# A short write and a wait on POOL behind each pair of result scatters in a mixture-of-experts tower

### Which function is being tuned?

```python
tidx, tw = _route(x, router_weight, e_bias)          # 4 of 16 experts for each token
g = jnp.einsum('th,eih->tei', x, gate_w)
u = jnp.einsum('th,eih->tei', x, up_w)
h = jax.nn.silu(g) * u
yo = jnp.einsum('tei,ehi->teh', h, down_w)
combine = jnp.zeros((T, E), tw.dtype).at[jnp.arange(T)[:, None], tidx].add(tw)
routed = jnp.einsum('te,teh->th', combine, yo)
shared = _mlp(hidden_states.reshape(-1, H), sh_gate_w, sh_up_w, sh_down_w)
out = routed + shared
```

### What was edited?

Behind the two result scatters of each pair POOL now calls `pause()`, which writes four idle columns and waits for that write; the kernel has the same call behind each of the last sixteen row scatters. Nothing else is changed.

```diff
             for p in range(PAIRS):
                 pool.wait_ge(yidx_done, p + 1)
                 pool.wait_ge(y_done, p + 1)
                 for j in range(2):
                     pool.indirect_dma_start(yr, bass.IndirectOffsetOnAxis(ap=yidx[:, p % YB, j:j + 1], axis=0), ys[:, p % YB, j, :], None,
                                             bounds_check=TOK * TOPK - 1, oob_is_err=False).then_inc(y_out[p % YB], 16)
+                pause()
```

### What does the profiler show before the change?

One profiled execution on the slowest core, in us unless ns is written; L12 is line 12 of the kernel. 1 busy time (PEld: TensorE's weight loads), 2 busy tenths in 40 slices (PEclk: granted clock), 3 DMA queues, 4 the chain that ended last, 5 costly groups with the idle time before them and its releaser, 6 DMA issues.

```text
span 333.9 us, 9337 instructions
## 1 busy us (share of the span) xinstructions
PE 306.4 (92%) x3243; PEld 242.2 (73%) x3243; DVE 204.5 (61%) x705; ACT 187.3 (56%) x377; POOL 175.4 (53%) x229
## 2 busy tenths in 40 slices
PE   3998969999899899999777999999999999999996
PEld 1576657677666566664457989989999999996575
DVE  3335996989687788889533766433333258786161
ACT  1467874668685895344204666665676666753132
POOL 0235001243776555647765657777777657567200
PEclk9999998979969999999979999999999999999999
DMA  7469600000221111212346776786545599991342
GB/s 201 146 196 408 270 4 2 4 0 4 75 93 52 71 69 71 87 50 102 119 144 204 220 235 224 250 253 200 191 158 167 154 374 328 322 333 57 122 179 79
DMA packets 30014, 51.91 MB, mean 155 GB/s; under 512 B 5514, under 2 KB 21135, under 8 KB 29968
## 3 DMA queue, kind: packets, MB, share of 16 engines
q1 hardware_dynamic: 20880, 31.91, 30.2%
q0 software_dynamic: 6912, 17.32, 13.7%
q10 hardware_dynamic: 2176, 2.10, 1.8%
HBM read 29.53 MB, written 23.86 MB: 160 GB/s over the span
## 4 chain that ended last, share of the span: by engine, by line
PE 61%; DVE 11%; ACT 7%; issue 7%; POOL 5%; SPq 4%; DMA 3%; DVEq 1%; POOLq 0%
PE banks L643 17%; PE banks L652 8%; PE banks L449 5%; POOL xs L1318 4%; PE banks L610 4%; PE banks L631 4%; ACT keo L775 4%; PE banks L549 3%; PE banks L462 3%; PE banks L492 3%; PE banks L539 2%; PE banks L676 2%; PE banks L470 2%; PE banks L688 2%; DMA xb<-xs 2%
## 5 line engine op out<-in xcount | busy, mean ns | idle before, releaser
L1340 POOL DMA_INDIRECT yr<-ys,yidx x80 | 80.0, 1001 | 32.4 <-issue 20.4
L1318 POOL DMA_INDIRECT xs<-xn,idx x64 | 63.6, 993 | 37.1 <-issue 15.3
L643 PE MATMUL banks<-xts,wgu 128*128 128x128 f32 x640 | 78.0, 275 | 0.0
L643 PEld LDWEIGHTS banks<-xts,wgu 128*128 128x128 f32 x640 | 74.7, 192 | 0.1
L652 PE MATMUL banks<-ffn,hb 128*128 x160 | 41.1, 380 | 0.0
L1242 DVE TENSOR_TENSOR hb<-g_s,banks 128x256 f32<-128x256 f32 x40 | 16.7, 418 | 36.7 <-ACT g_s L852 36.7
L852 ACT ACTIVATE g_s<-banks 128x256 f32<-128x256 f32 x40 | 15.3, 383 | 38.8 <-PE banks L643 38.8
L811 ACT ACTIVATE xts<-banks 128x512 f32<-128x512 f32 x40 | 23.6, 590 | 18.7 <-PE banks L631 17.1
L1278 POOL TENSOR_TENSOR rstd<-mv,rstd 128x2 f32<-128x2 f32 x16 | 3.2, 199 | 57.5 <-DVE mv L881 57.5
L1209 DVE COPY wgu<-ffn 128x512 f32 x40 | 18.5, 462 | 23.5 <-issue 18.7
L652 PEld LDWEIGHTS banks<-ffn,hb 128*128 128x128 f32 x160 | 27.4, 191 | 2.5 <-issue 0.4
(11 more groups left out here) (190 smaller groups left out, 519.2 us busy)
## 6 DMA issues: line engine op xcount, KB each, us to landing
xb<-xs SPq DMA_DIRECT2D x80, 136.0 KB, 2.5
yl<-yr SPq DMA_DIRECT2D x16, 512.0 KB, 5.3
ffn<-ffn_w SPq DMA_DIRECT2D x18, 384.0 KB, 8.0
xs<-zero SPq DMA_DIRECT2D x17, 136.0 KB, 5.8
out_t<-out_s ACTq DMA_DIRECT2D x8, 256.0 KB, 3.1
yr<-ys,yidx POOLq DMA_INDIRECT x80, 3.7
x_s<-x_t SPq DMA_DIRECT2D x8, 128.0 KB, 3.1
xs<-xn,idx POOLq DMA_INDIRECT x64, 2.5
```

Source lines behind the costliest of these rows:

```text
L643: last = pe.matmul(gu_bank(p)[:, j, a, :], wgu[:, p % HB, j, (a * KD + k) * P:(a * KD + k) * P + P], xts[:, p % XT, j, k, :], start=k == 0 ...
L1318: pool.indirect_dma_start(xs, bass.IndirectOffsetOnAxis(ap=idx[:, c * NT + t, j:j + 1], axis=0), xn2[2 * c + t // HT][:, t % HT, :], None, ...
L1340: pool.indirect_dma_start(yr, bass.IndirectOffsetOnAxis(ap=yidx[:, p % YB, j:j + 1], axis=0), ys[:, p % YB, j, :], None, bounds_check=TOK ...
```

### How fast was the old version?

| what | value |
|---|---|
| time, median of 3 | 337.06 us (335.39 to 338.38) |
| profiled execution, its own time | 335.93 us |
| its span | 333.9 us |
| PE busy | 306.4 us (92%) |
| DVE busy | 204.5 us (61%) |
| ACT busy | 187.3 us (56%) |
| POOL busy | 175.4 us (53%) |
| granted TensorE clock, mean | 0.973 |

### What happened to the run time?

The edit cost 3.5% of the run time.

| what | before | after |
|---|---|---|
| time, median of 10 | 336.84 us (335.21 to 340.32) | 350.26 us (345.72 to 355.31) |
| ratio | | 1.0348, 95% interval 1.0293 to 1.0402 |
| profiled execution, its own time | 335.93 us | 350.62 us |
| its span | 333.9 us | 348.8 us |
| granted TensorE clock, mean | 0.973 | 0.951 |

The change makes the kernel slower by 3.5%; the span grows by 14.9 us. PE's busy time hardly moves, 306.4 to 310.7 us. Executions of one kernel differ by up to 3%; the ratios leave out those more than 1.5% above the fastest, the medians and ranges keep them.

What follows compares the result with a forecast made beforehand. PE bounds the expert stage at 3.1 us a pair; pauses raise POOL to 3.23, so it never catches up. Last loads near 332.5 plus 16 end the span at 348.5; about 2.5 more gives 351 us, range 345 to 357.

Steps and rivals of the forecast that it cites:

- The cost of a pause: On POOL behind each pair's two result scatters: 0.62 us, somewhat more with longer writes, making a pair about 3.23 us.
- Eight buffers hide the lag for most of the stage: Eight result buffers were to keep POOL's lateness from PE for most of the expert stage, until results are read back.
- The stop near 275 us: SP's first result load, needing 24 pairs, waits until 280.5 us; pair 33's tiles queue behind it, stalling PE about 10 us.
- DVE's hold before the last pairs: Result loads needing 32 pairs come near 306 us and hold DVE a few microseconds more before its last pairs.
- PE's path: PE, delayed by its stall and DVE's hold, runs 11 to 14 us late, giving nearly the same end as the last loads.
- Two paths of the same length: Last result loads at about 332.5 us plus 16 us end the span near 348.5; PE's delayed path gives nearly the same.
- 3 us of slack: Between last result loads and span's end, 18.9 us before the change: 3 us estimated slack, since PE had shared work.
- the 2.5 us from span to time: About 2.5 us added to the forecast span end of 348.5 us to give the forecast time of 351 us.

### Why was the prediction right?

**The main cause.** The wait behind the added write costs POOL 0.6 us a pair. With it a pair takes POOL 3.14 us or more where PE needs 3.09, without it 2.55. POOL starts its result scatters late, at about 200 us, and before the change used its spare time to catch up. With the pauses it cannot, so its last scatter starts at 328.5 instead of 310.9 us, and everything that reads the scattered results back is late by 14 to 18 us. With the same write but the wait moved to where it was already met, the kernel took 337.34 us beside 337.76 us for the kernel before; with the wait right behind the write it took 350.26 us.

**The cost of a pause** was taken from the pauses that the kernel already had: 0.62 us and somewhat more where the write is longer, 3.23 us a pair over the stage. The trace after has 3.23. That the last digits meet is in part luck: 0.62 us on top of 2.55 is 3.17, and of the rest the longer writes, named in the forecast, make 0.03 us and scatters that take longer than 0.97 us another 0.06. This was the step that all the rest hung on, and a view of one engine's own rows gave it.

**Eight buffers hide the lag for most of the stage.** So it was forecast, and so it was: PE had no gap from 219 to 275 us. When the sixteen loads that read the results back no longer waited, PE had no gap later either, and the kernel took 335.4 us in its profiled execution, in which POOL's result scatters also began 5 us early, and 340.9 us as a median. Whether the 2.8 us between that median and the 338.2 us before are a real loss stays open: two of its six executions lie among those of the kernel before. DVE's wait for a scatter before it reuses an index buffer, 2.25 us there, is a possible path that the forecast put at nothing.

**The stop near 275 us.** Forecast was that SP's first load of results waits until 280.5 us with the next tiles behind it, and that PE stops for about 10 us. SP's load came at 278.7 us, PE stopped for 9.6 us. The count took 24 whole steps of 3.23 us, but the first 24 pairs took 3.19 and nothing waits for the last of the pauses; the last of the tiles behind the load then took 4.42 us to land, where the median is 2.5. So the size of the stop came out by two misses that offset each other. The forecast did not name that the clock falls in such a stop: the granted clock was 0.53 behind it, and the next pair took 6.14 us instead of 3.09, 3 us more.

**DVE's hold before the last pairs** was mis-sized. A few microseconds more were forecast for PE there; DVE waited 1.6 us at 311 us, but PE did not stop, because the earlier stop had already made PE late. This miss and the one on the clock nearly cancel, which is luck: PE's path was given 11 to 14 us and came to 13.8, about 1.1 of it from before its steady run.

**Two paths of the same length.** The forecast had the last loads at 332.5 us and the span's end 16 us behind them at 348.5; they came at 332.6, and the end 16.2 us behind them at 348.8. The estimate of 3 us of slack in it measured 2.7; the 2.5 us from span to time measured 1.8. The forecast gave nearly the same end for PE's path, and the runs show that the places are alternatives, not terms of a sum. With the first eight loads freed from their wait, PE's stop of 9.6 us at 275 us vanished and one of 6.3 us at 307 us came in its place; the kernel took 350.8 us. With twelve freed a stop of 9.4 us stood at 330 us, and it took 353.6 us. Only with all sixteen freed did the loss mostly go.

**The count of pauses is not the measure.** Pauses behind the last 16 of the 40 pairs alone cost nothing that could be measured (338.20 beside 338.19 us), since by then POOL had caught up and waited 0.83 us a pair anyway. Pauses behind the first 24 alone brought 349.0 us beside 337.8, nearly all of the loss, with a stop of PE of 9.59 us.

### What carries over to other kernels?

An engine that starts a stage late and catches up on spare time has little slack until it has caught up: compare its time for one step, with the addition in it, with that of the engine that sets the pace, and work out when its last step ends, rather than adding up the costs or looking at its busy share (53% here). Then list every consumer that waits for a count of its steps; a blocking wait in an in-order queue also holds back what stands behind it, here tiles that had nothing to do with it. Mending one such wait moves the stop to the next, so look for all of them or at the producer.

### What did the runs show of the hardware?

- The wait on POOL's own write costs far more than the write: 0.12 us for the write and 0.78 us idle behind it, against 0.19 us idle with no wait there. The write alone did not delay the next scatter: 1.27 us from start to start with it and without it.
- A stop of 9.6 us took PE to its lower clock level, and the pair behind it cost 3 us more; with the first twelve loads of results freed from their wait, sixteen products behind a stop of 9.4 us took 6.30 instead of 3.72 us. With the first eight freed the granted clock was 0.50 in the 4.0 us behind the stop of 6.33 us. The length of a short stop does not decide it alone: behind one of 2.88 us, with twelve freed, the granted clock stayed at 1.00, and behind one of 2.57 us, with pauses only behind pairs 24 to 39, it was 0.73 over the next 5.8 us.
- A stop need not come from the change. That stop of 2.57 us ended at 222.2 us, before the first of the added pauses, and PE's next gate-and-up step took 3.01 instead of 1.95 us. This execution took 341.32 us where six of the ten took at most 338.50, so at least here a part of the spread between executions of one kernel seems to arise in that stop.
- With twelve loads freed from their wait, five of them, of 512 KB each, were issued in one go, and a scatter of POOL issued just behind them took 8.83 us to land.
